# Graph layer and quantised FFN: edges ranked by tile, stacked halves of the neighbours' z, and x1's statistics from a row sum and a sum of squares

## The chip, the cores and the metric

One core of one Trainium2 chip. The metric is the device time of one execution in microseconds (us). Before the change the median of 3 runs is 1425.52 us (1425.22 to 1426.66).

## The reference, cut to what matters

There are N = 10000 nodes with D = 1024 numbers each, and 2500 drawn edges beside one self loop per node.

```python
def layernorm(x): m, v = mean(x), var(x); return (x - m) / sqrt(v + eps)

# graph layer
h    = layernorm(x) @ W.T + b
norm = deg[row] ** -0.5 * deg[col] ** -0.5
x    = x + segment_sum(norm[:, None] * h[col], row)

# FFN, its activations quantised to int8 by the 0.995 quantile of |.|, its weights ternary
h    = (layernorm(x) - mean) * rsqrt(var + 1e-5) * ln_g + ln_b
h    = gelu(qlinear(h, w1))
x    = x + qlinear(h, w2)
```

The x behind the graph layer is called x1 here, h2 is the normalised x1 times ln_g plus ln_b.

## The kernel before, in words

The rows are cut into 79 tiles of 128 (the last has 16). The program has three blocks in time. **The first block** (function `prepare`, 0 to 71 us) ranks the edges: it finds the few edges that are not loops, sorts them by destination on VectorE, gives each a slot in a table, 128 slots for a *pair* of tiles, by one-hot compares and products on TensorE, and gathers the degrees. It also turns W and splits it into two fp16 parts, Whi and Wlo. **The second block** (function `layers`, 71 to 1052 us) makes x1 and h2 of all tiles and stores them. **The third** finds the quantile, does the FFN and writes the result.

In the second block a tile goes through these stations, on five engines that hand over by semaphores, one per station:

- SyncE (SP) loads x (line 224), and stores x1 (772) and h2 (782). GpSimd gathers the neighbours' rows of x, once per pair of tiles (183 to 190).
- VectorE takes the row's mean and variance by two BN_STATS and a BN_AGGR (228 to 230), for a tile and, once per pair, for the gathered rows; it also compares the slots' keys with a row of numbers, which gives a selection matrix `hit` of 128 slots x 256 rows (250). ScalarE takes the root (269), VectorE makes the coefficients (236 to 239).
- ScalarE makes z of the tile's own rows in fp32 (`own_z`, 276), and z of the neighbours twice, in fp32 (284) and rounded to fp16 (286, the high half); GpSimd subtracts to have the low half in fp16 (298).
- TensorE turns z over into PSUM (`turn_over`): for each of eight chunks of 128 columns a transposition of the own z (316) and, added to it, two selection products of the neighbours' high and low half with `hit` (317, 318).
- ScalarE rounds the turned y to fp16 (292), VectorE takes the rest (264), and TensorE multiplies both with W in three combinations, 48 products of 512 columns (883).
- VectorE adds: x1 = product x degree factor + x (942). Then x1's mean and variance as above, its root on ScalarE (269), VectorE's two coefficients (956, 957).
- ScalarE normalises x1 into `hs` (831), GpSimd multiplies by ln_g (805) and adds ln_b (807): h2. ScalarE takes |h2| (840) and counts what lies above a bracket of the quantile (855). VectorE *keeps* candidates for the quantile: a masking pass (925), the 8 largest of a row (927) and a copy of them (928).

The order of the work is written out by hand. `steps_over` runs k from -1 upward, and every engine has its own function `step(k)`, so that one step holds work of several tiles. VectorE's is

```python
x_stats(k+2); g_stats(k+3) if k+3 is even       # with the compare for hit
x1(k-1)                                         # line 942
x_coef(k+2); g_coef(k+3) if even
stats of x1(k-1); y_low(k+1)
coefficients of x1(k-1)                         # waits for ScalarE's root
keep(k-3)
```

ScalarE's step is: roots of x(k+2) and of the neighbours (k+3), `y_high(k+1)`, `own_z(k+2)`, `neighbours_z(k+3)` if even, root of x1(k-1), normalise x1(k-1), |h2|(k-2), count. TensorE's is `turn_over(k+1)`, product of tile k. GpSimd's is the subtraction (k+3, if even), the gather of the next pair but one, then ln_g and ln_b of tile k-1. SyncE's is the store of x1(t), the load of x(t+4), the store of h2(t-1). A step with neighbours and one without alternate. Steps 0 to 7 are written out, in steps 8 to 11 a second keep pass is done for the sampled first four tiles, steps 8 to 71 run in hardware loops of four steps, the rest is written out again.

Of the kernel before, what the change touches and what calls it, by code (L numbers as in the profile page):

```python
# [50 lines left out]
GC = PAIRS * P  # L51

# [67 lines left out]
def build(nc, x_in, src_in, dst_in, w_in, b_in, lng_in, lnb_in, w1_in, w2_in, out):  # L120
# [42 lines left out]
    iota_two = sb(lay, "iota_two", [P, PAIRS, 2], BF16)  # L163
# [4 lines left out]
    edge_key = sb(lay, "edge_key", [P, PAIRS])  # L168
# [11 lines left out]
    def gather(pool, t, table=None):  # L180
# [7 lines left out]
        if table:  # L188
# [7 lines left out]
    rows_a, rows_b = sb(mid, "rows_a", [P, 7, D]), sb(mid, "rows_b", [P, 8, D])  # L196
# [6 lines left out]
    bst = {n: sb(mid, "bst_" + n, [P, 12]) for n in "xge"}  # L203
    mv = {n: sb(mid, "mv_" + n, [P, 4, 2]) for n in "xge"}
# [8 lines left out]
             "x1_stats_ready x1_std_ready x1_coef_ready h0_ready h1_ready h2_ready abs_ready kept "  # L213
# [65 lines left out]
    def neighbours_z(act, t):  # L279
# [5 lines left out]
        after(act, S["turned"], t.t - 2)  # L285
# [16 lines left out]

    def turn_over(pe, t):
# [3 lines left out]
        pe.wait_ge(S["g_high_ready"], j + 1)  # L307
        pe.wait_ge(S["g_low_ready"], j + 1)
# [4 lines left out]
        for d in range(DC):  # L313
# [3 lines left out]
            nc.tensor.matmul(o, zghi[:, t.po, dd], sel, start=False, stop=False)  # L317
            last = nc.tensor.matmul(o, zglo[:, t.po, dd], sel, start=False, stop=True)  # L318
# [5 lines left out]
    with ExitStack() as c:  # L324
# [8 lines left out]
        few_parts = sb(c, "few_parts", [EP, 4, CK], I32)  # L333
        group = sb(c, "group", [EP, CK], BF16)
        two = sb(c, "two", [EP, 5, CK, 2], BF16)
        base_two = sb(c, "base_two", [EP, PAIRS, 2], BF16)
# [41 lines left out]
        with nc.Block() as block:  # L378
# [124 lines left out]
            def _(dve):  # L503
# [136 lines left out]
                for d in range(3):  # L640
                    low(d)
# [1244 lines left out]
```

## Time and profile before

| what | before |
|---|---|
| median of 3 runs | 1425.52 us (1425.22 to 1426.66) |
| the profiled execution | 1426.75 us |
| its span in the profile | 1425.0 us |
| mean granted TensorE clock | 0.896 of full speed |
| TensorE busy | 1151.1 us (81%) |
| VectorE busy | 1219.7 us (86%) |
| ScalarE busy | 738.1 us (52%) |
| GpSimd busy | 632.0 us (44%) |
| chain that ended last | DMA 9%, no engine over 1% |

The span is the time from the first to the last instruction of the profiled execution; what lies around it is 1.75 us there. Busy shares are means over all three blocks. In the profile's forty slices TensorE is at 9 tenths or more from the second slice to the thirtieth, that is through the second block, and VectorE there is at 7 to 9. The chain that ended last speaks of the end of the third block alone. The second block must therefore be read from the timeline of each engine.

### The profile page before, as it was taken

Reading aid. Unit: us, or ns where it says so; the run is one execution under the profiler, and the core shown is the slowest. Engines: PE = TensorE matmul, PEld = TensorE weight load, DVE = VectorE, ACT = ScalarE, POOL = GpSimd, SP = SyncE. Lnnn points to the kernel's source line nnn. Section 1 sums busy time; section 2 is a strip of 40 time slices with the busy share of each in tenths; the row PEclk is TensorE's granted clock in tenths of the full one; section 3 lists DMA queues with packets and bytes.
Section 4 is the critical chain, followed back from the end, with each engine's and each line's share of the span. In section 5 each row is a group of like instructions: output and inputs, shape, how many; then the busy total and the mean of one; then the engine's idle time right before and its main releaser. Section 6 shows DMA issues by size and latency. Waiting matters only on the chain. (4 is left out here: it accounts for less than half of the span.)

```text
span 1425.0 us, 24883 instructions
## 1 busy us (share of the span) xinstructions
PE 1151.1 (81%) x7484; PEld 634.4 (45%) x7484; DVE 1219.7 (86%) x2601; ACT 738.1 (52%) x973; POOL 632.0 (44%) x394
## 2 busy tenths in 40 slices
PE   1699999999999999999999999999911888223322
PEld 1555554555555555555555555555501666110000
DVE  8777799999899998988898889888757899778877
ACT  7455555565656566665666665656420899200000
POOL 1244654656565656565565656565423233000000
PEclk9899999999999999999999999999965899655555
DMA  3334434444444444444444444443229998429999
GB/s 150 105 104 148 148 119 147 162 147 153 143 157 150 156 145 156 148 152 140 162 148 147 162 147 162 147 161 120 89 84 411 391 374 338 177 95 414 410 395 398
DMA packets 77577, 273.14 MB, mean 192 GB/s; under 512 B 11068, under 2 KB 11076, under 8 KB 77540
## 3 DMA queue, kind: packets, MB, share of 16 engines
q1 hardware_dynamic: 59236, 210.74, 41.5%
q10 hardware_dynamic: 11264, 40.97, 7.0%
q0 software_dynamic: 7040, 21.00, 4.7%
q8 instruction: 17, 0.28, 0.1%
q14 instruction: 20, 0.16, 0.0%
HBM read 149.74 MB, written 122.92 MB: 191 GB/s over the span
## 5 line engine op out<-in xcount | busy, mean ns | idle before, releaser
L883 PE MATMUL prod<-Whi,yhi 128*128 128x512 f16 x1264 | 377.0, 380 | 2.8 <-PEq L378 2.8
L883 PE MATMUL prod<-Wlo,yhi 128*128 128x512 f16 x1264 | 377.1, 380 | 0.0
L883 PE MATMUL prod<-Whi,ylo 128*128 128x512 f16 x1264 | 376.4, 379 | 0.0
L805 POOL TENSOR_TENSOR rows_b<-rows_b,lng 128x1024 f32<-128x1024 f32 x79 | 188.8, 2390 | 102.7 <-ACT rows_b L831 101.9
L298 POOL TENSOR_TENSOR rows_b<-rows_a,rows_b 128x1024 f16<-128x1024 f32 x40 | 85.2, 2130 | 260.2 <-ACT rows_b L286 253.5
L807 POOL TENSOR_TENSOR rows_b<-rows_b,lnb 128x1024 f32<-128x1024 f32 x79 | 188.4, 2385 | 6.2
L883 PEld LDWEIGHTS prod<-Wlo,yhi 128*128 128x128 f16 x1264 | 124.0, 98 | 149.9 <-issue 1.3
L883 PEld LDWEIGHTS prod<-Whi,ylo 128*128 128x128 f16 x1264 | 123.9, 98 | 149.9 <-issue 1.5
L883 PEld LDWEIGHTS prod<-Whi,yhi 128*128 128x128 f16 x1264 | 120.6, 98 | 133.5 <-issue 3.5
L316 PE MATMUL zT<-ident,rows_a 128*128 128x128 f32 x632 | 149.1, 280 | 5.0 <-ACT rows_a L276 3.1
L925 DVE SCALAR_TENSOR_TENSOR mask<-rows_b,brk 128x1024 f32<-128x1024 f32 (+1 forms) x75 | 150.7, 2010 | 1.9 <-ACT rows_b L840 1.9
L318 PE MATMUL zT<-hit,rows_b 128*128 128x128 f16 x632 | 139.5, 221 | 0.0
L317 PE MATMUL zT<-hit,rows_b 128*128 128x128 f16 x632 | 139.5, 221 | 0.0
L831 ACT ACTIVATE rows_b<-x,cf_e 128x1024 f32<-128x1024 f32 x79 | 98.1, 1242 | 65.3 <-DVE cf_e L957 65.3
L1823 PE MATMUL o_po<-w2T,o_q 64*128 64x512 bf16 x158 | 45.1, 613 | 105.4 <-DVE o_q L1849 105.4
L942 DVE SCALAR_TENSOR_TENSOR x<-prod,dout,rows_a 128x1024 f32<-128x1024 f32 x79 | 101.1, 1280 | 32.0 <-PE prod L883 27.8
L292 ACT ACTIVATE yhi<-zT 128x1024 f16<-128x1024 f32 x79 | 80.2, 1016 | 80.2 <-PE zT L318 80.2
L276 ACT ACTIVATE rows_a<-rows_a,cf_x 128x1024 f32<-128x1024 f32 x79 | 97.8, 1237 | 43.9 <-DVE cf_x L239 43.5
L927 DVE MAX8 top<-mask 128x8 f32<-128x1024 f32 (+1 forms) x79 | 97.0, 1228 | 7.1
L264 DVE TENSOR_TENSOR ylo<-zT,yhi 128x1024 f16<-128x1024 f32 x79 | 94.6, 1198 | 5.5 <-ACT yhi L292 5.5
L316 PEld LDWEIGHTS zT<-ident,rows_a 128*128 128x128 f32 x632 | 89.4, 142 | 14.9 <-issue 6.0
L1559 ACT ACTIVATE x_resident<-h_pT,h_pos 128x1024 bf16<-128x1024 bf16 x79 | 85.8, 1106 | 17.3 <-PE h_pT L1517 15.8
(303 smaller groups left out, 1893.1 us busy)
## 6 DMA issues: line engine op xcount, KB each, us to landing
rows_a<-in_x SPq DMA_DIRECT2D x78, 512.0 KB, 4.5
x_rows<-x SPq DMA_DIRECT2D x78, 512.0 KB, 2.9
h_rows<-rows_b SPq DMA_DIRECT2D x78, 512.0 KB, 4.9
x_resident<-h_rows SPq DMA_DIRECT2D x78, 512.0 KB, 5.4
x_resident<-x_rows SPq DMA_DIRECT2D x40, 512.0 KB, 14.7
out_rows<-x_resident ACTq DMA_DIRECT2D x40, 512.0 KB, 5.8
o_x<-x_rows SPq DMA_DIRECT2D x38, 512.0 KB, 6.4
out_rows<-o_x ACTq DMA_DIRECT2D x38, 512.0 KB, 6.7
```

The lines of the kernel that those rows point to most:

```text
L264: nc.vector.tensor_tensor(ylo[:, t.odd, :], zT[t.odd][:, :], yhi[:, t.odd, :], ALU.subtract)\
L276: nc.scalar.activation(z32[:, t.odd, :], xs[:, t.slot, :], ACT.Identity, bias=cf["x"][:, t.slot, 1:2], scale=cf["x"][:, t.slot, 0:1]).then ...
L316: nc.tensor.matmul(o, z32[:, t.odd, dd], ident[:, :], start=True, stop=False, is_transpose=True)
L317: nc.tensor.matmul(o, zghi[:, t.po, dd], sel, start=False, stop=False)
L318: last = nc.tensor.matmul(o, zglo[:, t.po, dd], sel, start=False, stop=True)
L805: nc.gpsimd.tensor_tensor(hs[:, b.slot, :], hs[:, b.slot, :], lng[:, :], ALU.mult).then_inc(S["h1_ready"], 1)
L807: nc.gpsimd.tensor_tensor(hs[:, b.slot, :], hs[:, b.slot, :], lnb[:, :], ALU.add).then_inc(S["h2_ready"], 1)
L831: nc.scalar.activation(hs[:, b.slot, :], x1[:, b.odd, :], ACT.Identity, bias=cf["e"][:, b.slot, 1:2], scale=cf["e"][:, b.slot, 0:1]).then_ ...
L883: last = nc.tensor.matmul(prod[t.odd][:, hh], y[:, t.odd, dd], W[:, d, hh], start=(d == 0 and y is yhi and W is Whi), stop=(d == DC - 1 an ...
L925: st.link(v.scalar_tensor_tensor(out=mask[0:rows, :], in0=v_in[0:rows, :], scalar=brk[0:rows, 1:2], in1=v_in[0:rows, :], op0=ALU.is_le, op ...
L927: st.link(v.max(top8[0:rows, t.slot, :], mask[0:rows, :]))
L942: v.scalar_tensor_tensor(out=x1[:, b.odd, :], in0=prod[b.odd][:, :], scalar=dout[:, bass.ds(b.t, 1)], in1=xs[:, b.slot, :], op0=ALU.mult, ...
```

## The change

Two things are changed in the second block, and the first block follows the first of them.

*The turn-over.* The edges of a pair are put into the table by tile: 64 slots for each tile of a pair, not 128 for both. The two fp16 halves of the neighbours' z are then laid under one another by four SBUF-to-SBUF transfers of 64 rows on SyncE's queue (`stack`), so that one tensor of 128 rows holds the high and the low half of one tile's 64 neighbours. TensorE's turn-over has one selection product per chunk instead of two. `hit` is made by two compares of 128 columns, as the keys of the two halves stand on different partitions for the two tiles.

*x1's statistics.* The pass that makes x1 also gives its row sum; a scalar instruction makes the negative mean of it. ScalarE sums the squares of x1 less its mean in a pass of its own and takes the root. The two BN_STATS and the BN_AGGR of x1 on VectorE go.

*First block.* The ranks come from a count by tile (80 columns, not 40) with 80 short products and a scan over 40 numbers, not over 1600; the keys of the halves are swapped across partitions by two products; the first pair's halves are stacked before the first turn-over.

```diff
@@ class and buffers
-    edge_key = sb(lay, "edge_key", [P, PAIRS])
+    edge_key = sb(lay, "edge_key", [P, PAIRS, 2])
-    rows_a, rows_b = sb(mid, "rows_a", [P, 7, D]), sb(mid, "rows_b", [P, 8, D])
+    rows_a, rows_b = sb(mid, "rows_a", [P, 9, D]), sb(mid, "rows_b", [P, 8, D])
+    zst = rows_a[:, 7:9, :].rearrange("p a d -> p (a d)").bitcast(F16).rearrange("p (o u d) -> p o u d", o=2, u=2)
+    stacked = [sem(mid, f"neighbours_stacked{i}") for i in range(2)]
@@ g_stats
-        nc.vector.tensor_scalar(hit[:, t.po, :], iota[:, :], edge_key[:, bass.ds(t.half, 1)], None, ALU.is_equal)\
-            .then_inc(S["hits_ready"], 1)
+        for u in range(2):
+            last = nc.vector.tensor_scalar(hit[:, t.po, u * P:(u + 1) * P], iota[:, 0:P],
+                                           edge_key[:, bass.ds(t.half, 1), u], None, ALU.is_equal)
+        last.then_inc(S["hits_ready"], 1)
@@ neighbours_z and neighbours_low
-        after(act, S["turned"], t.t - 2)
+        after(act, stacked[t.po], 64 * t.turn)
-        after(pool, S["turned"], t.t - 2)
+        after(pool, stacked[t.po], 64 * t.turn)
@@ SyncE's new function, in step(t) for t + 3 (if even) ahead of the store of x1(t)
+    def stack(sp, t):
+
+        o, upper_half, lower_half = t.po, slice(HALFP, P), slice(0, HALFP)
+        if not isinstance(t.i, int) or t.t > 2:
+            wait_alone(sp, S["turned"], t.t - 2)
+        wait_alone(sp, S["g_high_ready"], t.half + 1)
+        sp.dma_start(zst[lower_half, o, 0, :], zghi[lower_half, o, :]).then_inc(stacked[o], 16)
+        sp.dma_start(zst[upper_half, o, 1, :], zghi[upper_half, o, :]).then_inc(stacked[o], 16)
+        wait_alone(sp, S["g_low_ready"], t.half + 1)
+        sp.dma_start(zst[upper_half, o, 0, :], zglo[lower_half, o, :]).then_inc(stacked[o], 16)
+        sp.dma_start(zst[lower_half, o, 1, :], zglo[upper_half, o, :]).then_inc(stacked[o], 16)
@@ turn_over
-        pe.wait_ge(S["g_high_ready"], j + 1)
-        pe.wait_ge(S["g_low_ready"], j + 1)
+        pe.wait_ge(stacked[t.po], 64 * t.turn + 64)
-            nc.tensor.matmul(o, zghi[:, t.po, dd], sel, start=False, stop=False)
-            last = nc.tensor.matmul(o, zglo[:, t.po, dd], sel, start=False, stop=True)
+            last = nc.tensor.matmul(o, zst[:, t.po, t.odd, dd], sel, start=False, stop=True)
@@ prepare, the ranks
-                st.link(v.tensor_tensor_scan(run[:, :, :].rearrange("p t c -> p (t c)"), hg, hg, 0.0, ALU.add, ALU.max))
...
+                v.tensor_tensor(as_two(hot_t), by_two(iota16[0:EP, P:P + TG]).broadcast_to([EP, CK, PAIRS, 2]),
+                                edges_by(TG, TILE), ALU.is_equal).then_inc(s_grp, 1)
...
+                st.link(v.tensor_tensor_scan(place[:, 1, :], same[:, :], same[:, :], 0.0, ALU.mult, ALU.add))
...
+                for e in range(CK):
+                    nc.tensor.matmul(pcnt[0:EP, 0:TG], upper[:, :], hot_t[:, e, :], start=(e == 0), stop=(e == CK - 1))
...
+                for u, (own_half, other) in enumerate(((slice(0, HALFP), slice(HALFP, P)), (slice(HALFP, P), slice(0, HALFP)))):
+                    v.tensor_copy(edge_key[own_half, :, u], tab[own_half, 2, :])
+                    last = v.tensor_copy(edge_key[other, :, u], pcnt[other, 184:184 + PAIRS])
@@ layers, ScalarE's step
-                        root(act, "e", "x1_stats_ready", "x1_std_ready", b, b.t + 1, 1.0 + EPS_LN, eps_xx)
+                        act.wait_ge(S["x1_mean_ready"], b.t + 1)
+                        nc.scalar.activation(junk_sq[:, :], x1[:, b.odd, :], ACT.Square, bias=less_mean[:, s],
+                                             accum_out=squares[:, s]).then_inc(S["x1_squares_ready"], 1)
+                        act.wait_ge(S["x1_squares_ready"], b.t + 1)
+                        nc.scalar.activation(std["e"][:, s], squares[:, s], ACT.Sqrt, bias=eps_xx[:, 0:1],
+                                             scale=(1.0 + EPS_LN) / D).then_inc(S["x1_std_ready"], 1)
@@ layers, VectorE's step
-                                               in1=xs[:, b.slot, :], op0=ALU.mult, op1=ALU.add).then_inc(S["x1_ready"], 1)
+                                               in1=xs[:, b.slot, :], op0=ALU.mult, op1=ALU.add,
+                                               accum_out=total[:, b.slot:b.slot + 1]).then_inc(S["x1_ready"], 1)
-                        stats(st, "e", x1[:, b.odd, :], b.slot, "x1_stats_ready")
+                        v.tensor_scalar(less_mean[:, b.slot:b.slot + 1], total[:, b.slot:b.slot + 1], -1.0 / D, None, ALU.mult)\
+                            .then_inc(S["x1_mean_ready"], 1)
```

What this moves on two engines, in the order in which the program issues it:

ScalarE, a step with neighbours of the second block, before (`std_x`, `std_g` and `std_e` are the roots for x, the neighbours and x1; `yhi` is the turned y; `rows_a`, `rows_b` hold z, `hs` and |h2|):

```order
L292 ACTIVATE yhi<-zT 128x1024 [waits multiplied,turned]
L276 ACTIVATE rows_a<-rows_a,cf_x 128x1024 [waits turned,x_coef_ready]
L284 ACTIVATE rows_a<-xg,cf_g 128x1024 [waits g_low_ready,g_coef_ready]
L286 ACTIVATE rows_b<-xg,cf_g 128x1024 [waits turned]
L269 ACTIVATE std_e<-mv_e,eps_xx 128x1 [waits x1_stats_ready]
L831 ACTIVATE rows_b<-x,cf_e 128x1024 [waits h2_stored0,x1_coef_ready]
```

The same step after the change:

```order
L297 ACTIVATE yhi<-zT 128x1024 [waits multiplied,turned]
L281 ACTIVATE rows_a<-rows_a,cf_x 128x1024 [waits turned,x_coef_ready]
L289 ACTIVATE rows_a<-xg,cf_g 128x1024 [waits g_low_ready,g_coef_ready]
L291 ACTIVATE rows_b<-xg,cf_g 128x1024 [waits neighbours_stacked0]
L858 ACTIVATE junk_squares,x_squares<-x,x_less_mean 128x1024 [waits x1_mean_ready]
L861 ACTIVATE std_e<-x_squares,eps_xx 128x1 [waits x1_squares_ready]
L865 ACTIVATE rows_b<-x,cf_e 128x1024 [waits h2_stored0,x1_coef_ready]
```

The pass with the squares stands between the z passes and the root of x1, and the root waits for it; the fp16 half of the neighbours waits for the stacks of the pair before last.

VectorE, a step without neighbours, before, from the x1 pass on (`neg_scale` and `cf` are coefficients):

```order
L942 SCALAR_TENSOR_TENSOR x<-prod,dout,rows_a 128x1024 [waits h0_ready,x1_stored1,multiplied]
L236 RECIPROCAL rcp_x<-std_x 128x1 [waits x_std_ready]
L237 TENSOR_SCALAR cf_x<-rcp_x,own 128x1 [waits layers_dve_steps]
L238 TENSOR_SCALAR neg_scale<-rcp_x,own 128x1
L239 TENSOR_SCALAR cf_x<-mv_x,neg_scale,own 128x1 [waits layers_dve_steps]
L228 BN_STATS bst_e<-x 128x6 [waits x1_ready]
L229 BN_STATS bst_e<-x 128x6
L230 BN_AGGR mv_e<-bst_e 128x2 [waits layers_dve_steps]
L264 TENSOR_TENSOR ylo<-zT,yhi 128x1024 [waits multiplied,y_high_ready]
L956 RECIPROCAL cf_e<-std_e 128x1 [waits x1_std_ready]
```

The same step after the change:

```order
L976 SCALAR_TENSOR_TENSOR x,x_total<-prod,dout,rows_a 128x1024 [waits h0_ready,x1_stored1,multiplied]
L239 RECIPROCAL rcp_x<-std_x 128x1 [waits x_std_ready]
L240 TENSOR_SCALAR cf_x<-rcp_x,own 128x1 [waits layers_dve_steps]
L241 TENSOR_SCALAR neg_scale<-rcp_x,own 128x1
L242 TENSOR_SCALAR cf_x<-mv_x,neg_scale,own 128x1 [waits layers_dve_steps]
L985 TENSOR_SCALAR x_less_mean<-x_total 128x1 [waits x1_ready]
L269 TENSOR_TENSOR ylo<-zT,yhi 128x1024 [waits multiplied,y_high_ready]
L992 RECIPROCAL cf_e<-std_e 128x1 [waits x1_std_ready]
```

Three instructions on x1 have become one of one column, which stands at the same place, behind the coefficients of the next tile. SyncE's queue, after the change, in a step before the hardware loop that stacks a pair (the transfer of 227 is the load of x, as 224 before):

```order
L314 DMA rows_a<-rows_b 64x1024 [waits g_high_ready,turned]
L315 DMA rows_a<-rows_b 64x1024
L317 DMA rows_a<-rows_b 64x1024 [waits g_low_ready]
L318 DMA rows_a<-rows_b 64x1024
L799 DMA x_rows<-x 128x1024 [waits x1_ready]
L227 DMA rows_a<-in_x 128x1024 [waits x1_ready]
L809 DMA h_rows<-rows_b 128x1024 [waits h2_ready]
```

The four transfers stand ahead of the store of x1, the load of x and the store of h2, which are the whole of the queue's step before.

## Rows read from the trace of the kernel before

**Rows 1.** TensorE's timeline, one tile (start us, us, engine line operation, [idle before <-releaser]).
```profile
710.48 0.27 PE L316 MATMUL zT<-ident,rows_a 128*128 128x128 f32 x1
710.59 0.22 PE L317 MATMUL zT<-hit,rows_b 128*128 128x128 f16 x1
712.29 0.59 PE L883 MATMUL prod<-Whi,yhi 128*128 128x512 f16 x2
724.46 0.59 PE L883 MATMUL prod<-Whi,yhi 128*128 128x512 f16 x2
```

**Rows 2.** VectorE's timeline, the x1 passes of tiles 5, 11, 31, 75 and 78.
```profile
145.94 1.28 DVE L942 SCALAR_TENSOR_TENSOR x<-prod,dout,rows_a 128x1024 f32<-128x1024 f32 x1 [2.70 <-PE prod L883]
230.44 1.28 DVE L942 SCALAR_TENSOR_TENSOR x<-prod,dout,rows_a 128x1024 f32<-128x1024 f32 x1 [0.24 <-issue]
470.16 1.28 DVE L942 SCALAR_TENSOR_TENSOR x<-prod,dout,rows_a 128x1024 f32<-128x1024 f32 x1 [0.23 <-issue]
1003.20 1.27 DVE L942 SCALAR_TENSOR_TENSOR x<-prod,dout,rows_a 128x1024 f32<-128x1024 f32 x1
1037.38 1.28 DVE L942 SCALAR_TENSOR_TENSOR x<-prod,dout,rows_a 128x1024 f32<-128x1024 f32 x1 [4.08 <-PE prod L883]
```

**Rows 3.** VectorE's timeline, the steps that begin at 470.16 and at 481.56.
```profile
472.23 0.68 DVE L228 BATCH_NORM_STATS2 bst_e<-x 128x6 f32<-128x512 f32 x1
473.74 1.20 DVE L264 TENSOR_TENSOR ylo<-zT,yhi 128x1024 f16<-128x1024 f32 x1
474.85 0.15 DVE L956 RECIPROCAL cf_e<-std_e 128x1 f32<-128x1 f32 x1
475.17 1.28 DVE L925 SCALAR_TENSOR_TENSOR mask<-rows_b,brk 128x1024 f32<-128x1024 f32 x1
481.09 0.54 DVE L250 TENSOR_SCALAR hit<-iota,edge_key 128x256 f16<-128x256 f32 x1
481.56 1.27 DVE L942 SCALAR_TENSOR_TENSOR x<-prod,dout,rows_a 128x1024 f32<-128x1024 f32 x1
487.78 2.83 DVE L925 SCALAR_TENSOR_TENSOR mask<-rows_b,brk 128x1024 f32<-128x1024 f32 x1
```

**Rows 4.** ScalarE's timeline, the same two steps.
```profile
472.43 1.24 ACT L276 ACTIVATE rows_a<-rows_a,cf_x 128x1024 f32<-128x1024 f32 x1 [1.25 <-DVE cf_x L239]
473.86 0.29 ACT L269 ACTIVATE std_e<-mv_e,eps_xx 128x1 f32<-128x1 f32 x1 [0.19 <-DVE mv_e L230]
477.75 1.15 ACT L855 ACTIVATE junk_layers<-rows_b,nhigh 128x1024 bf16<-128x1024 f32 x1 [0.19 <-ACT rows_b L840]
478.81 0.19 ACT L855 ACTIVATION_READ_ACCUMULATOR junk_layers<-rows_b,nhigh  x1
483.73 1.24 ACT L276 ACTIVATE rows_a<-rows_a,cf_x 128x1024 f32<-128x1024 f32 x1 [1.33 <-DVE cf_x L239]
484.87 1.23 ACT L284 ACTIVATE rows_a<-xg,cf_g 128x1024 f32<-128x1024 f32 x1
```

**Rows 5.** GpSimd's timeline, the same two steps.
```profile
479.13 2.36 POOL L807 TENSOR_TENSOR rows_b<-rows_b,lnb 128x1024 f32<-128x1024 f32 x1
487.39 2.13 POOL L298 TENSOR_TENSOR rows_b<-rows_a,rows_b 128x1024 f16<-128x1024 f32 x1 [5.91 <-ACT rows_b L286]
```

**Rows 6.** VectorE's timeline near the end of the second block.
```profile
1043.57 0.08 DVE L928 DVE_READ_ACCUMULATOR cand<-top 128x1 f32 x1
1043.57 2.21 DVE L925 SCALAR_TENSOR_TENSOR mask<-rows_b,brk 128x1024 f32<-128x1024 f32 x1
```

**Rows 7.** The timeline of the first block, VectorE and TensorE.
```profile
12.34 3.49 DVE L556 TENSOR_TENSOR_SCAN G<-G 125x1600 bf16<-125x1600 bf16 x1
64.78 0.45 PE L316 MATMUL zT<-ident,rows_a 128*128 128x128 f32 x1 [1.84 <-POOL rows_b L298]
```

**Rows 8.** The page's DMA issues, SyncE (out<-in, queue, count, KB, median us to landing).
```profile
x_rows<-x SPq DMA_DIRECT2D x78, 512.0 KB, 2.9
```

**Rows 9.** Instructions by line, ScalarE (count, busy us, mean ns, idle before).
```profile
L445 ACT ACT_TABLE_LOAD x1 | 1.3, 1283 | 0.0
```

More of the change, by code:

```diff
@@ L332, in build @@
         lost = sb(c, "lost", [EP, 2])
[L333 to L336, printed above, removed]
+        few_parts = sb(c, "few_parts", [EP, 6, CK], I32)
+        same = sb(c, "same", [EP, CK])
+        place = sb(c, "place", [EP, 2, CK])
+        two = sb(c, "two", [EP, 6, CK, 2], BF16)
+        base16 = sb(c, "base16", [EP, TG], F16)
         hot_lo = rows_a[0:EP, :, :].rearrange("p k d -> p (k d)").bitcast(BF16)[:, 0:EC * P].rearrange("p (c t) -> p c t", t=P)
@@ L394, in _ @@
                 sp.dma_start(dis_dram.rearrange("(p t) a -> p (t a)", t=TILES), dis8[:, :]).then_inc(s_tab, 16)
+                stack(sp, Tile(0, 0))
                 sp.wait_ge(s_tab, 16)
@@ L471, in fill_table, with swap_halves @@
                     last.then_inc(s_slots, 1)
+                def swap_halves():
+                    pe.wait_ge(s_at, 2)
+                    for lo, hi in ((0, HALFP), (HALFP, P)):
+                        last = nc.tensor.matmul(pcnt[lo:lo + HALFP, 184:184 + PAIRS], identf[:, P - hi:P - lo], tab[:, 2, :],
+                                                start=True, stop=True)
+                    last.then_inc(s_slots, 1)
                 def turn_w(d):
@@ L497, in _ @@
                 fill_table()
-                for d in range(2, DC):
+                turn_w(2)
+                swap_halves()
+                for d in range(3, DC):
                     turn_w(d)
@@ L580, in _ @@
                 dve.wait_ge(s_off, 1)
-                st.link(v.scalar_tensor_tensor(out=base_two[:, :, :], in0=twice(pcnt[0:EP, 0:PAIRS]), scalar=-1.0,
-                                               in1=twice(ends[:, 0, 0:PAIRS]), op0=ALU.add, op1=ALU.subtract))
-                st.link(v.tensor_tensor(as_two(run[:, :, :]), as_two(run[:, :, :]),
-                                        base_two[:, :, :].unsqueeze(2).broadcast_to([EP, PAIRS, CK // 2, 2]), ALU.add))
-                st.link(v.tensor_tensor(run[:, :, :], run[:, :, :], hot_g[:, :, :], ALU.mult))
-                for n in (20, 10, 5, 2):
-                    m = 2 * n if n != 2 else 4
-                    st.link(v.tensor_tensor(run[:, 0:n, :], run[:, 0:n, :], run[:, m - n:m, :], ALU.add))
-                st.link(v.tensor_tensor(run[:, 0, :], run[:, 0, :], run[:, 1, :], ALU.add))
-                v.tensor_tensor(two[:, RANK, :, :], twice(run[:, 0, :]), twice(run[:, 4, :]), ALU.add).then_inc(s_rank, 1)
-                v.tensor_reduce(small[:, 6:7], pcnt[:, 48:49 + PAIRS], AX, ALU.max).then_inc(s_rank, 1)
+                st.link(v.tensor_copy(base16[:, :], pcnt[0:EP, 0:TG]))
+                st.link(v.tensor_tensor(run[:, :, :], hot_t[:, :, :], base16[:, :].unsqueeze(1).broadcast_to([EP, CK, TG]), ALU.mult))
+                for n in (40, 20, 10):
+                    st.link(v.tensor_tensor(run[:, :, 0:n], run[:, :, 0:n], run[:, :, n:2 * n], ALU.add))
+                st.link(v.tensor_reduce(place[:, 1, :], run[:, :, 0:10], AX, ALU.add))
+                v.tensor_tensor(two[:, RANK, :, :], twice(place[:, 0, :]), twice(place[:, 1, :]), ALU.add).then_inc(s_rank, 1)
+                v.tensor_reduce(small[:, 6:7], pcnt[:, TG:2 * TG + 1], AX, ALU.max).then_inc(s_rank, 1)
                 v.tensor_tensor(as_two(hot_c), by_two(iota16[0:EP, 64:64 + PAIRS]).broadcast_to([EP, CK, PAIRS // 2, 2]),
@@ L723, in build @@
         x1 = sb(c, "x1", [P, 2, D])
+        junk_sq = sb(c, "junk_squares", [P, D], BF16)
+        total, less_mean, squares = (sb(c, "x1_" + n, [P, 4]) for n in ("total", "less_mean", "squares"))
         vsam = sb(c, "vsam", [P, SAMPLE, D])
@@ L770, in step @@
                     rows, dst = place(t)
+                    e = t.plus(3)
+                    if e.odd == 0 and e.within(0, TILES):
+                        stack(sp, e)
                     after(sp, S["x1_ready"], t.t + 1)
@@ L782, in store_h2 @@
                     sp.dma_start(h2_dram[dst, :], hs[0:rows, t.slot, :]).then_inc(h2_out[t.slot], 16)
+                stack(sp, Tile(0, 2))
                 for k in range(4):
@@ L981, in bracket @@
                     v.engine_nop().then_inc(S["bracket_ready"], 1)
-                per = (2 * 4 + 2) + 4 + 2 * 4 + 2 * 2 + 2 * 4
+                per = (1 * 4 + 2) + 4 + 2 * 4 + 2 * 2 + 2 * 4
                 def late(k):
```

86 lines of the change are left out of this document (41 added, 45 removed).

## The prediction, made before the changed kernel had run

> **What bounds the kernel now.** I read the profile in this order: the timeline of TensorE in one tile, the passes that make x1 (line 942) through the whole second block, then one round of VectorE, ScalarE and GpSimd together.
>
> [Rows 1] are TensorE. A tile takes 724.46 - 712.29 = 12.17 us, with no gap. Of these the eight chunks of the turn-over take 712.29 - 710.48 = 1.81 us, 0.226 each; the transposition takes 0.11 of a chunk, so the two selection products take 0.056 each. The other 10.36 us are the product with W. Four tiles are 48.66 us.
>
> [Rows 2] are the x1 passes of tiles 5, 11, 31, 75 and 78. Tile 5 waits 2.70 us for TensorE. From tile 11 to 31 there is no such wait in these rows: 470.16 - 230.44 = 239.72 us for 20 tiles, 47.94 per four, which is faster than TensorE's 48.66. VectorE is behind there (four tiles have an extra keep pass) and catches up at its own speed. So the trace shows what VectorE's ring takes when nothing else holds it: **47.9 us per four tiles, only 0.7 below TensorE**. From tile 11 to 75 it is 772.76 us, 48.30 per four.
>
> [Rows 3 to 5] show what the ring is made of. A step starts at its x1 pass, S. VectorE makes the coefficients of the next tile, ScalarE uses them for z (line 276), in every second step also for the neighbours (lines 284 and 286), then takes the root of x1's variance (269); VectorE needs that root before the mask (925). In the step without neighbours (S = 470.16) the root is done at 473.86 + 0.29 = 474.15, before VectorE asks at 474.85: no wait. In the step with neighbours (S = 481.56) the mask is issued at 487.78 and lasts 2.83 instead of 1.28: it ends 1.08 us after GpSimd's subtraction (487.39 + 2.13), so that subtraction, not the root, sets its end.
>
> **The change part by part.**
>
> *Turn-over.* One selection product per chunk goes: 8 x 0.056 = 0.45 us a tile, 11.72 instead of 12.17, 46.86 per four. That is below the ring's 47.9, so from here on the ring is the bound wherever it is not made shorter, and only part of the 35 us in 79 tiles can be had.
>
> *x1's statistics.* VectorE loses two passes and an aggregate per tile, 473.74 - 472.23 = 1.51 us [rows 3], and gains one scalar instruction. But ScalarE gains a pass of the form of line 855, 1.06 us and then 0.19 for its accumulator [rows 4], between z and the root, and VectorE waits for the root.
> - Step without neighbours: z is issued at 472.43; a following pass starts 1.14 later (483.73 to 484.87), so the square starts at 473.57, its sum is read by 474.82. The root then waits for its own engine's sum. No row shows that wait; from below it costs 0, and from above 0.19, as the pass of line 855 waits for the one of 840 on the same engine [rows 4]; I take 0.15, near that row. With the root's 0.29 and a few hundredths to VectorE the reciprocal stands at 475.30, against 474.85: **+0.45**, from +0.30 to +0.49.
> - Step with neighbours: z, two neighbour passes, square, root put the mask at about S + 7.6, but GpSimd's subtraction still ends at S + 7.96, since everything ahead of it stands as before. **+0**. The 1.5 us that VectorE sheds turn into waiting in both steps.
> - Hits: two compares of 128 columns for one of 256. The first still waits for GpSimd's addition (479.13 + 2.36 [rows 5]; the compare at 481.09 lasts 0.54 for that reason, rows 3). The second adds 0.08, between 0 and 0.15.
> - The row sum of the x1 pass: its read-out starts together with the next instruction elsewhere (both at 1043.57 [rows 6]), so 0.02 per tile; bounds 0 and the read-out's own 0.08.
>
> Per pair of tiles: 0.45 + 0.08 + 2 x 0.02 = **0.57 us**, bounds 0.33 and 0.82. Four tiles: 47.92 + 1.14 = 49.06, bounds 48.6 and 49.6 (47.92 is the 47.94 above, taken over the whole stretch from 11 to 41).
>
> A page speaks against the row sum. The mask pass has two fp32 inputs in SBUF and lasts 1.28 [rows 3], no longer than x1's 1.27 with one input in PSUM; by these rows nothing doubles. The Trainium skill (Vector Engine (DVE) Microarchitecture Reference, Points that are easy to get wrong) says such a pass with two SBUF sources that aren't bf16 runs at half speed, with no port left for the accumulator's read-out. By that rule the mask should already be slow, and the trace does not agree; what a summing x1 pass does, no run here shows, and it is a rival below.
>
> *Second block, summed.* Up to tile 6 TensorE is the bound: seven shorter turn-overs, 7 x 0.45 = -3.1. Tiles 6 to 11: 2.5 pairs, +1.4. Tiles 11 to 75: 16 x (49.06 - 48.30) = **+12.2** (bounds +4.5 and +20). Tiles 75 to 78: there are no new loads or neighbours, VectorE is free, and before it waited for TensorE three times: 1037.38 - 1003.20 = 34.18. Now TensorE is ahead until z of tile 78, ready 3.5 us after x1 of tile 75 (472.43 - 470.16 to its start, 1.24 the pass); a turn-over of 1.36 (1.81 - 0.45) and two products of 10.36 follow, 25.8 with the hand-overs: **-8.4**. After the last x1 pass +0.2 for the longer chain. Together +2.3.
>
> *Stacking.* Four transfers of 64 rows per pair, issued by SyncE. SyncE's queue holds x1's store and x's load behind them, but those wait for the x1 pass one step later anyway. In the loop z's low half ends at S + 8, the stack is there by S + 12, and the pair's first turn-over waits for an own z of the next step, at about S + 16: 0, and the margin is 4 us. ScalarE and GpSimd wait for stacks two pairs back: 0.
>
> *First block.* The first turn-over starts at 64.78, released by GpSimd's subtraction [rows 7]. Now transfers lie between: 2.9 us from issue to landing (x1's stores [rows 8], four times larger, the nearest row) and one hand-over more like the 0.19 of [rows 4]: +3.1, bounds +1.5 and +5. That turn-over loses eight products, each up to twice the 0.056 (its transposition lasts 0.45, not 0.27): -0.9. The ranking of the edges changes: the scan over 1600 numbers (3.49 us [rows 7]) goes; a compare becomes twice as wide, and so do a product and the sums behind it; 80 short matmuls run beside the next large compare. I take an estimate of -1.0, between the whole scan less a microsecond (-2.5) and half a microsecond more than before (+0.5). The swapped keys fall in the wait for the gathered rows, 0. Sum **+1.2**, bounds -1 and +3.
>
> *All:* +2.3 + 1.2 = **+3.5 us**. The third block is untouched. The profiled execution took 1426.75 (span 1425.0), the median is 1425.52; the sum on the execution gives 1430.2, on the median **1429.0**. About 0.2% (2.85 us) is what a measurement of this kernel can tell from no change. The bounds taken together give -6.5 and +14: 1419 to 1440.
>
> **The rivals.**
> - *TensorE stays the bound* (faster). If the ring got below 46.9 us per four tiles, the kernel would gain 78 x 0.45 = 35, less the 1.2: about 1392. For it: VectorE sheds 1.5 us a tile, and VectorE is busy in nearly every row. Against it: the ring's last wait in one step is GpSimd, in the other it becomes the root. Chance 0.10.
> - *The summing x1 pass delays what stands behind it* (slower). Place: between line 942 and the reciprocal for the next coefficients, in every step. Each 0.1 us there is 0.4 per four tiles, 6.4 us by tile 75, and 0.5 before. At 0.2 the kernel takes about 1442. It decides from 0.1 upward. Chance 0.07.
> - *Half speed for that pass.* The pass of 1.28 [rows 2] would take about 1.07 more, an estimate, as a fixed part of it does not double, in each of 64 tiles of the ring and some ten others: about 1510. This is the price of the page's rule above. Chance 0.02.
> - *The new function makes ScalarE reload its table.* One load is 1.28 us [rows 9]; two in each of 79 tiles: +203, 1630. The order of the changed program has three loads, as before. The Trainium skill (ScalarE: Activation LUTs, What ACT_TABLE_LOAD costs) gives 2.66 us for a switch with its drain, and names no set that holds both functions; by it the rival would be +420. Chance 0.01.
>
> **How the numbers follow.** The ring case has 0.80, 1429, its own range 1420 to 1438. Of it 0.08 lies below 1422.7, 0.34 within 0.2%, 0.38 above. With the rivals: faster 0.08 + 0.10 = 0.18, same 0.34, slower 0.38 + 0.10 = 0.48. The range 1419 to 1440 leaves out the first rival, the last two, half of the second and the ring case's ends, about 0.2.
>
> **What would show it.** In the changed profile: TensorE at 46.9 us per four tiles where it runs free, and waiting for z (line 281) in the loop; x1 passes 49.1 us apart per four tiles from tile 12 on, none of them waiting for TensorE between tiles 12 and 75; VectorE idle before the reciprocal of line 992, 1.5 to 2 us in one step and 3 in the other; the mask of the step with neighbours still ending 1.1 us after GpSimd's subtraction; 25.8 us from x1 of tile 75 to that of 78. I am wrong if the x1 passes come closer than 48.3 per four tiles, or if TensorE still has no waits.

## The result, and the profile after

The changed kernel takes 1416.29 us (median of 5, 1415.79 to 1419.77), before 1425.52 us. The ratio is 0.9943, with a 95% interval of 0.9929 to 0.9958: faster by 0.57%. The profiled execution took 1418.03 us with a span of 1416.3, 8.7 us less than the span before. The forecast was 3.5 us more.

The busy times of the page, of the changed kernel:

```profile
PE 1127.2 (80%) x6934; PEld 600.9 (42%) x6934; DVE 1076.4 (76%) x2565; ACT 830.2 (59%) x1131; POOL 630.4 (45%) x393
```

TensorE is down by 24 us, VectorE by 143, ScalarE up by 92. The time moved by 9. What these engines gave and took has therefore nearly all become waiting; the stretches tell where. The passes that make x1, of tiles 0, 11, 75 and 78 (VectorE's timeline of the changed kernel):

```profile
84.65 1.28 DVE L976 SCALAR_TENSOR_TENSOR x<-prod,dout,rows_a 128x1024 f32<-128x1024 f32 x1
228.14 1.28 DVE L976 SCALAR_TENSOR_TENSOR x<-prod,dout,rows_a 128x1024 f32<-128x1024 f32 x1 [0.24 <-issue]
1006.83 1.27 DVE L976 SCALAR_TENSOR_TENSOR x<-prod,dout,rows_a 128x1024 f32<-128x1024 f32 x1
1032.53 1.28 DVE L976 SCALAR_TENSOR_TENSOR x<-prod,dout,rows_a 128x1024 f32<-128x1024 f32 x1 [4.17 <-PE prod L917]
```

Before, the x1 pass of tile 0 was

```profile
85.17 1.28 DVE L942 SCALAR_TENSOR_TENSOR x<-prod,dout,rows_a 128x1024 f32<-128x1024 f32 x1
```

Together with [rows 2] these give the table. The pass of tile 6 stood at 160.38 before and stands at 157.20 now; the last lines of the table are taken from the start of VectorE's last pass over a tile (the 8 largest, line 927 before) and of the third block's first instruction (1050.41 and 1059.44 before, 1045.47 and 1051.28 now).

| stretch | before | after | change | forecast |
|---|---|---|---|---|
| start to x1 of tile 0 | 85.17 | 84.65 | -0.5 | +1.2 |
| x1 of tile 0 to 6 | 75.21 | 72.55 | -2.7 | -3.1 |
| x1 of tile 6 to 11 | 70.06 | 70.94 | +0.9 | +1.4 |
| x1 of tile 11 to 75 | 772.76 | 778.69 | +5.9 | +12.2 |
| x1 of tile 75 to 78 | 34.18 | 25.70 | -8.5 | -8.4 |
| x1 of tile 78 to VectorE's last pass | 13.03 | 12.94 | -0.1 | +0.2 |
| to the third block's first instruction | 9.03 | 5.81 | -3.2 | 0 |
| third block | | | -0.6 | 0 |

The signs of the middle lines are as forecast: the front and the tail are shorter, the loop is longer. The step from the second block to the third, and the third block itself, were forecast at 0. All of this compares one profiled execution with one.

**The ring.** VectorE's timeline of the changed kernel, a step without neighbours (from 471.74) and one with (from 483.60):

```profile
471.74 1.28 DVE L976 SCALAR_TENSOR_TENSOR x<-prod,dout,rows_a 128x1024 f32<-128x1024 f32 x1 [0.23 <-issue]
472.94 0.08 DVE L976 DVE_READ_ACCUMULATOR x<-prod,dout,rows_a 128x1 f32 x1
472.94 0.16 DVE L239 RECIPROCAL rcp_x<-std_x 128x1 f32<-128x1 f32 x1
...
476.75 0.16 DVE L992 RECIPROCAL cf_e<-std_e 128x1 f32<-128x1 f32 x1 [1.66 <-ACT std_e L861]
477.08 1.28 DVE L959 SCALAR_TENSOR_TENSOR mask<-rows_b,brk 128x1024 f32<-128x1024 f32 x1
...
483.02 0.65 DVE L254 TENSOR_SCALAR hit<-iota,edge_key 128x128 f16<-128x128 f32 x2
483.60 1.27 DVE L976 SCALAR_TENSOR_TENSOR x<-prod,dout,rows_a 128x1024 f32<-128x1024 f32 x1
...
490.77 0.16 DVE L992 RECIPROCAL cf_e<-std_e 128x1 f32<-128x1 f32 x1 [3.09 <-ACT std_e L861]
491.10 1.56 DVE L959 SCALAR_TENSOR_TENSOR mask<-rows_b,brk 128x1024 f32<-128x1024 f32 x1
```

The summing x1 pass lasts what it lasted, its read-out starts together with the next instruction, and that one starts 1.20 us after the start of the pass, as it did before (470.16 to 471.36). VectorE then idles 1.66 us before the reciprocal in the one step and 3.09 in the other, each time for ScalarE's root. Together with [rows 3]: the reciprocal stands at S + 5.01 and not S + 4.69; in the step with neighbours the mask ends at 492.66, S + 9.06, where it was S + 9.05. ScalarE's timeline, the same two steps:

```profile
474.01 1.24 ACT L281 ACTIVATE rows_a<-rows_a,cf_x 128x1024 f32<-128x1024 f32 x1 [1.27 <-DVE cf_x L242]
475.17 1.14 ACT L858 ACTIVATE junk_squares<-x,x_less_mean 128x1024 bf16<-128x1024 f32 x1
476.21 0.19 ACT L858 ACTIVATION_READ_ACCUMULATOR junk_squares<-x,x_less_mean 128x1 f32 x1
476.43 0.30 ACT L861 ACTIVATE std_e<-x_squares,eps_xx 128x1 f32<-128x1 f32 x1
...
489.19 1.13 ACT L858 ACTIVATE junk_squares<-x,x_less_mean 128x1024 bf16<-128x1024 f32 x1
490.23 0.19 ACT L858 ACTIVATION_READ_ACCUMULATOR junk_squares<-x,x_less_mean 128x1 f32 x1
490.44 0.29 ACT L861 ACTIVATE std_e<-x_squares,eps_xx 128x1 f32<-128x1 f32 x1
```

The sum is read out by 476.40 and the root starts at 476.43: the root waits 0.03 us, not the 0.15 taken. GpSimd's timeline, the same steps:

```profile
481.05 2.35 POOL L835 TENSOR_TENSOR rows_b<-rows_b,lnb 128x1024 f32<-128x1024 f32 x1
489.45 2.13 POOL L303 TENSOR_TENSOR rows_b<-rows_a,rows_b 128x1024 f16<-128x1024 f32 x1 [6.05 <-ACT rows_b L291]
```

The subtraction ends at 491.58; the mask that stands beside it ends 1.08 us later, where [rows 3, 5] give 1.09 for before. The addition ends at 483.40, and x1 follows 0.20 later, where it was 0.07 (481.49 to 481.56): the second compare costs 0.13. The same difference stands where no instruction of GpSimd is near: the two compares last 0.43 us at 212.54 of the changed kernel, the one 0.30 at 214.90 of the kernel before.

TensorE's timeline, the start of a turn-over in the loop, with its wait for the own z (line 281):

```profile
719.08 0.30 PE L332 MATMUL zT<-ident,rows_a 128*128 128x128 f32 x1 [0.86 <-ACT rows_a L281]
719.22 0.22 PE L333 MATMUL zT<-hit,rows_a 128*128 128x128 f16 x1
```

One selection product per chunk has gone, and TensorE now has waits in the loop, where it had none.

**First block.** The scan, and what lies ahead of the first turn-over (the timeline of the changed kernel):

```profile
12.96 0.24 DVE L581 TENSOR_TENSOR_SCAN place<-same 125x40 f32<-125x40 f32 x1
...
60.22 2.11 POOL L303 TENSOR_TENSOR rows_b<-rows_a,rows_b 128x1024 f16<-128x1024 f32 x1 [7.16 <-issue]
62.35 0.46 SPq L317 DMA_DIRECT2D rows_a<-rows_b  x1
62.86 0.60 SPq L318 DMA_DIRECT2D rows_a<-rows_b  x1
...
65.31 0.45 PE L332 MATMUL zT<-ident,rows_a 128*128 128x128 f32 x1 [4.68 <-issue]
```

GpSimd's subtraction before:

```profile
62.42 2.11 POOL L298 TENSOR_TENSOR rows_b<-rows_a,rows_b 128x1024 f16<-128x1024 f32 x1 [6.76 <-issue]
```

The subtraction ends at 62.33, where it ended at 64.53; it is 2.2 us earlier with the new ranking. Of this 0.54 stands ahead of VectorE's first instruction (4.39 in place of 4.93), as GpSimd no longer writes a row of numbers that the old ranking compared with. From there to the turn-over 2.98 us pass instead of 0.25: the stacks. The page's DMA issues have the stacks with

```profile
rows_a<-rows_b SPq DMA_DIRECT2D x160, 128.0 KB, 2.4
```

that is 2.4 us to landing.

**Between the blocks.** All engines pass a branch over a fallback that is not needed, and meet behind it. The branch of TensorE (instructions by line, the branch alone: count, duration in ns, start), of the kernel before:

```profile
L1030 PEldq COMPARE_BRANCH  x1: 3776/3776/3776, 1055.3 to 1055.3; - x1
```

and of the changed kernel:

```profile
L1066 PEldq COMPARE_BRANCH  x1: 367/367/367, 1050.4 to 1050.4; - x1
```

Before, the other engines are through by 1055.9 and TensorE at 1059.1, 3.2 us behind them; now the last is VectorE, at 1051.0. One branch, 3.78 us against 0.37, makes the whole 3.2 us. (The experiments count this gap from the end of VectorE's last instruction of the block: 7.6 us before, 4.4 now.)

### The profile page after: what moved, and what is told of

It is laid out like the page before. It is cut to its first block and busy times, and to the rows that moved or that the text cites. A ratio compares the mean times of both kernels' runs of the same rounds, so it can differ in the third digit from the quotient of the medians.

```text
span 1416.3 us, 24094 instructions
## 1 busy us (share of the span) xinstructions
PE 1127.2 (80%) x6934; PEld 600.9 (42%) x6934; DVE 1076.4 (76%) x2565; ACT 830.2 (59%) x1131; POOL 630.4 (45%) x393
## 5 line engine op out<-in xcount | busy, mean ns | idle before, releaser
L992 DVE RECIPROCAL cf_e<-std_e 128x1 f32<-128x1 f32 x79 | 12.9, 164 | 181.9 <-ACT std_e L861 181.9
L332 PE MATMUL zT<-ident,rows_a 128*128 128x128 f32 x632 | 118.6, 281 | 31.4 <-ACT rows_a L281 26.7
L333 PE MATMUL zT<-hit,rows_a 128*128 128x128 f16 x632 | 113.3, 221 | 0.0
L959 DVE SCALAR_TENSOR_TENSOR mask<-rows_b,brk 128x1024 f32<-128x1024 f32 (+1 forms) x75 | 104.7, 1396 | 1.9 <-ACT rows_b L874 1.9
L858 ACT ACTIVATE junk_squares<-x,x_less_mean 128x1024 bf16<-128x1024 f32 x79 | 89.6, 1134 | 6.7 <-DVE x_less_mean L985 6.7
```

Of the source, the lines that this page charges most:

```text
L332: nc.tensor.matmul(o, z32[:, t.odd, dd], ident[:, :], start=True, stop=False, is_transpose=True)
L333: last = nc.tensor.matmul(o, zst[:, t.po, t.odd, dd], sel, start=False, stop=True)
L858: nc.scalar.activation(junk_sq[:, :], x1[:, b.odd, :], ACT.Square, bias=less_mean[:, s], accum_out=squares[:, s]).then_inc(S["x1_squares_r ...
L959: st.link(v.scalar_tensor_tensor(out=mask[0:rows, :], in0=v_in[0:rows, :], scalar=brk[0:rows, 1:2], in1=v_in[0:rows, :], op0=ALU.is_le, op ...
```

## The experiments

My theory after the result: in the second block the ring decides (x1 pass, ScalarE's squares and root, normalising, GpSimd's two passes, compare, x1 pass), the squares make it longer, and TensorE's shorter turn-over pays only where the ring does not hold it. The rival: VectorE's shorter work is what made the kernel faster, by whatever way.

### The turn-over alone (stack_stats)

```diff
-                        nc.scalar.activation(junk_sq[:, :], x1[:, b.odd, :], ACT.Square, bias=less_mean[:, s],
-                                             accum_out=squares[:, s]).then_inc(S["x1_squares_ready"], 1)
...
+                        root(act, "e", "x1_stats_ready", "x1_std_ready", b, b.t + 1, 1.0 + EPS_LN, eps_xx)
...
-                        v.tensor_scalar(less_mean[:, b.slot:b.slot + 1], total[:, b.slot:b.slot + 1], -1.0 / D, None, ALU.mult)\
+                        stats(st, "e", x1[:, b.odd, :], b.slot, "x1_stats_ready")
```

> The change to the turn-over alone: edges by tile, stacked halves, one selection product per chunk, two compares; x1's mean and variance by BN_STATS and BN_AGGR on VectorE as before the change. Theory of the ring (the changed kernel is held by the chain x1 pass, ScalarE's pass and root, normalising, GpSimd, compare, and the squares lengthened it): the step without neighbours goes back from 11.86 us to about 11.5 (11.40 before, plus 0.13 for the second compare), four tiles from 48.71 to about 48.1, so x1 of tile 75 follows that of tile 11 by about 770 us instead of 778.7; about 1408 us. Rival (VectorE's load counts: 1.4 us of passes are given back to it in every tile): slower than the changed kernel, 1430 us or more.

Measured 1407.69 us, ratio to before 0.9874 (0.9857 to 0.9890). x1 of tiles 11 and 75:

```profile
227.75 1.28 DVE L968 SCALAR_TENSOR_TENSOR x<-prod,dout,rows_a 128x1024 f32<-128x1024 f32 x1 [0.24 <-issue]
996.65 1.26 DVE L968 SCALAR_TENSOR_TENSOR x<-prod,dout,rows_a 128x1024 f32<-128x1024 f32 x1
```

768.90 us for 64 tiles, four tiles at 48.08 once the start is over; the steps without neighbours 11.52 and 11.44 us in turn. The ring's forecast holds in each number: giving VectorE 1.4 us per tile back makes the kernel 8.6 us *faster*.

### The squares alone (squares_alone)

The change to x1's statistics on the turn-over and the edges of before.

```diff
 on the kernel before
-                        root(act, "e", "x1_stats_ready", "x1_std_ready", b, b.t + 1, 1.0 + EPS_LN, eps_xx)
+                        nc.scalar.activation(junk_sq[:, :], x1[:, b.odd, :], ACT.Square, bias=less_mean[:, s],
+                                             accum_out=squares[:, s]).then_inc(S["x1_squares_ready"], 1)
...
-                        stats(st, "e", x1[:, b.odd, :], b.slot, "x1_stats_ready")
+                        v.tensor_scalar(less_mean[:, b.slot:b.slot + 1], total[:, b.slot:b.slot + 1], -1.0 / D, None, ALU.mult)\
```

> The change to x1's statistics alone, on the turn-over, edges and first block of the kernel before. Theory of the ring: the step without neighbours becomes 0.33 us longer, four tiles 48.6 us where VectorE is behind instead of 47.92, and TensorE's 48.66 elsewhere; tile 11 to 75 about 777 us instead of 772.8, the last tiles as before (34.2 us from 75 to 78): about 1430 us. Rival (VectorE's shorter work lets the kernel run at TensorE's pace): 1425.5 us or less. Between VectorE's last pass of the second block and the first instruction of the third 7.6 us, as before, if that gap goes with TensorE's code, which is that of the kernel before.

Measured 1427.34 us, ratio 1.0011 (1.0002 to 1.0021). x1 of tiles 11, 75 and 78:

```profile
233.32 1.28 DVE L950 SCALAR_TENSOR_TENSOR x<-prod,dout,rows_a 128x1024 f32<-128x1024 f32 x1 [0.24 <-issue]
1011.36 1.27 DVE L950 SCALAR_TENSOR_TENSOR x<-prod,dout,rows_a 128x1024 f32<-128x1024 f32 x1
1040.28 1.28 DVE L950 SCALAR_TENSOR_TENSOR x<-prod,dout,rows_a 128x1024 f32<-128x1024 f32 x1 [4.18 <-PE prod L891]
```

778.04 us from 11 to 75 is the longer ring (the step without neighbours 11.73 in place of 11.40). Four tiles take 48.66, which is TensorE's own pace too, so the pace alone does not tell the two apart; that no x1 pass from tile 11 to 76 waits for TensorE does. And from 75 to 78 it takes 28.92, not 34.18: TensorE had run ahead, and the tail gave 5.3 us back. I had missed that. From the first x1 pass to the last the squares cost 0.7 us (952.95 against 952.21). The rival falls here too: with the root where it is, 1.4 us less per tile on VectorE buy nothing. TensorE's branch lasts as before, with the code of before on that engine:

```profile
L1040 PEldq COMPARE_BRANCH  x1: 3796/3796/3796, 1058.1 to 1058.1; - x1
```

In the profiled execution, which at 1429.70 us is the slowest of the ten, the x1 pass of tile 0 also comes 2.2 us later than before, although the first block is but for one merged semaphore that of before. Of this 0.9 us are there when GpSimd's first subtraction starts (63.31 against 62.42); why is open. Most of the rest goes with TensorE's clock: in the product of tile 0, which starts at 72.1 here and at 71.1 before, two instructions take 1.06 us at a granted clock of 0.50 (1.2 GHz) and 0.59 at 1.00 (2.4 GHz), and the clock rises between 77 and 78 us here, between 74 and 75 before. So the first line of the table above can differ by a microsecond or two from run to run.

### The squares ahead of z (squares_early)

```diff
 in VectorE's step, directly behind the x1 pass
+                        v.tensor_scalar(less_mean[:, b.slot:b.slot + 1], total[:, b.slot:b.slot + 1], -1.0 / D, None, ALU.mult)\
...
                     if f.within(0, TILES):
                         x_coef(dve, st, f)
 in ScalarE's step
+                    early_root = b.within(0, TILES) and (not edges)
+                    if early_root:
+                        squares_and_root(b)
                     if f.within(0, TILES):
                         own_z(act, f)
```

> The changed kernel, with x1's mean taken directly behind the x1 pass, and in steps without neighbours the pass with the squares and the root ahead of the next tile's own z on ScalarE. Theory of the ring: in these steps the root is done some 1.4 us earlier, and normalising, GpSimd's two passes and the compare that closes the step move with it; the step falls from 11.86 us to about 10.5, a pair to 22.8, below TensorE's 23.43, so TensorE is the bound with 46.9 us per four tiles in the loop; tile 11 to 75 about 750 us instead of 778.7, the last tiles 33.8 instead of 25.7; about 1393 us. Rival (the step without neighbours is held by something other than the root): no change, 1416 us.

Measured 1391.72 us, ratio 0.9764 (0.9748 to 0.9780). x1 of tiles 11, 75 and 78:

```profile
226.83 1.28 DVE L984 SCALAR_TENSOR_TENSOR x<-prod,dout,rows_a 128x1024 f32<-128x1024 f32 x1 [0.24 <-issue]
979.33 1.26 DVE L984 SCALAR_TENSOR_TENSOR x<-prod,dout,rows_a 128x1024 f32<-128x1024 f32 x1
1007.23 1.28 DVE L984 SCALAR_TENSOR_TENSOR x<-prod,dout,rows_a 128x1024 f32<-128x1024 f32 x1 [4.17 <-PE prod L925]
```

ScalarE's timeline in a step without neighbours (from 698.33):

```profile
699.84 1.15 ACT L854 ACTIVATE junk_squares<-x,x_less_mean 128x1024 bf16<-128x1024 f32 x1 [0.51 <-DVE x_less_mean L989]
700.90 0.18 ACT L854 ACTIVATION_READ_ACCUMULATOR junk_squares<-x,x_less_mean 128x1 f32 x1
701.12 0.30 ACT L857 ACTIVATE std_e<-x_squares,eps_xx 128x1 f32<-128x1 f32 x1
701.32 1.23 ACT L281 ACTIVATE rows_a<-rows_a,cf_x 128x1024 f32<-128x1024 f32 x1
```

and VectorE's reciprocal and mask behind it:

```profile
701.76 0.15 DVE L1000 RECIPROCAL cf_e<-std_e 128x1 f32<-128x1 f32 x1
702.08 1.56 DVE L967 SCALAR_TENSOR_TENSOR mask<-rows_b,brk 128x1024 f32<-128x1024 f32 x1
```

The root is done by 701.42, before VectorE asks, and this step falls to 10.5 us. 752.50 us from 11 to 75; four tiles 47.04. The forecast had 46.9 with TensorE as the bound. It was not yet: no x1 pass between tiles 6 and 76 waits for TensorE, and 27.90 us from 75 to 78, where TensorE needs 33.8 (the next run), say that it was ahead, so the ring, at 47.04, still was the bound. The ring itself was forecast at 22.8 us a pair and takes 23.5: the other step without neighbours falls only to 10.9, and the two steps with neighbours grow by 0.23 each, to 12.58 and 13.06. That is as much as the mean, now taken ahead of the next tile's coefficients, puts their reciprocal back (708.82 to 710.25, 1.43 us after the start of the x1 pass and not 1.20).

### The squares ahead of z in every step (squares_first_always)

```diff
 against squares_early
-                    early_root = b.within(0, TILES) and (not edges)
+                    early_root = b.within(0, TILES) and (True)
```

> As squares_early, but with the squares and the root ahead of the own z in every step, those with neighbours too. Theory of the ring: in the loop TensorE is the bound already (740 of 740 us busy from 245 to 985 us in squares_early), so nothing changes there: 47.06 us per four tiles; between tiles 6 and 11, where VectorE has a second keep pass and TensorE waits, the root of the step with neighbours comes 3 us earlier and the mask no longer stands beside GpSimd's subtraction, so that stretch falls from 69.9 us towards 65: about 1388 us. Rival (the neighbours' z, and with it GpSimd's subtraction and the stacks, comes about half a microsecond later and this lengthens the step): 1392 us or more, and TensorE waits for stacks or z.

Measured 1382.56 us, ratio 0.9695 (0.9678 to 0.9711): faster than both kernels, and than expected. VectorE's x1 passes of tiles 11, 75 and 78, and of a step in the loop the mask and an x1 pass:

```profile
221.98 1.28 DVE L984 SCALAR_TENSOR_TENSOR x<-prod,dout,rows_a 128x1024 f32<-128x1024 f32 x1 [0.24 <-issue]
...
500.50 3.07 DVE L967 SCALAR_TENSOR_TENSOR mask<-rows_b,brk 128x1024 f32<-128x1024 f32 x1
...
519.85 1.28 DVE L984 SCALAR_TENSOR_TENSOR x<-prod,dout,rows_a 128x1024 f32<-128x1024 f32 x1 [2.08 <-PE prod L925]
...
965.23 1.28 DVE L984 SCALAR_TENSOR_TENSOR x<-prod,dout,rows_a 128x1024 f32<-128x1024 f32 x1 [2.43 <-PE prod L925]
...
999.03 1.28 DVE L984 SCALAR_TENSOR_TENSOR x<-prod,dout,rows_a 128x1024 f32<-128x1024 f32 x1 [4.17 <-PE prod L925]
```

From tile 6 to 11 it takes 64.26 us (70.94 in the changed kernel), from 11 to 75 743.25, and x1 waits for TensorE again, 2.08 us and 2.43. The ring alone runs at 45.9 us per four tiles while it catches up (tiles 15 to 27); from tile 29 on x1 waits for TensorE, and TensorE's 46.9 hold it. My expectation for the loop (no change) fell with its ground: 740 of 740 us busy in squares_early was no proof that TensorE was the bound, as the ends of products are modelled. The rival (a later subtraction) fell too. The mask of 3.07 us no longer stands beside the subtraction; it stands beside GpSimd's addition of ln_b and ends 1.08 us behind that (503.57 and 502.49):

```profile
500.13 2.36 POOL L835 TENSOR_TENSOR rows_b<-rows_b,lnb 128x1024 f32<-128x1024 f32 x1
```

What this costs comes out of slack: the x1 pass at 519.85 still waits 2.08 us for TensorE. Not run was this order with BN_STATS and BN_AGGR on VectorE, so of the 25.1 us between stack_stats and this kernel it is not shown how much is the order alone and how much VectorE's shorter work, once the root is out of its way.

### The branch (longer_code, more_products)

```diff
                 for k in range(HI, TILES):
                     step(Tile(0, k))
+                for _ in range(76):
+                    pe.nop(nofuse=True)
```

> The changed kernel, with 76 no-operations on TensorE behind its last product of the second block, where it is idle, so that the branch over the unused fallback stands as far into TensorE's program as in the kernel before. Theory that the 3.2 us gained between second and third block come from where TensorE's code lies: the gap from VectorE's last pass of the second block to the first instruction of the third goes from 4.4 to about 7.6 us, with TensorE's arrival behind the branch the last by over 2 us; about 1419.5 us. Rival (the gap depends on the stores or on the state of the engines): gap 4.4 us, 1416.3 us.

Measured 1416.49 us, gap as in the changed kernel. It tells nothing: no row of its profile shows these no-operations, and it has as many instructions as that of the changed kernel (24094). So with products, each of them two instructions, a weight load and a multiplication:

```diff
+                for _ in range(38):
+                    nc.tensor.matmul(zT[0][:, 0:P], Whi[:, 0, 0:P], hit[:, 0, 0:P], start=True, stop=True)
```

> The changed kernel with 38 short products of no use behind TensorE's last product of the second block, so that as many instructions as in the kernel before stand ahead of TensorE's branch over the fallback (the no-operations of longer_code did not reach the chip: no row of the profile shows them). Theory that the gap goes with where the branch and its target lie in TensorE's code: the branch takes about 3.8 us as before, not 0.37, and the third block starts 3.3 us later, 7.6 us after VectorE's last pass. Rival (it goes with something else that differs, such as what TensorE did before): 0.37 us and a gap of 4.4.

A single execution, 1422.83 us. TensorE's timeline and its branch:

```profile
1033.78 2.29 PE L951 MATMUL zT<-hit,Whi 128*128 128x128 f16 x38
```

```profile
L1068 PEldq COMPARE_BRANCH  x1: 3391/3391/3391, 1051.8 to 1051.8; - x1
```

The products end at 1036.1, long before the block does, and the branch behind them takes 3.39 us: TensorE arrives at 1055.3, the next last engine at 1052.4. The same work with more code ahead of the branch brings the wait back. The branch's rows in the other runs go with it: 0.37 us in all five kernels with the shorter turn-over and nothing added that shows in the profile, 3.8 in the two with the turn-over of before. A wait for code would fit: the page has two queues of kind instruction, q8 and q14, and in the three runs with the long branch each of them moves one block while it lasts (1055.3 to 1059.1 before); in the changed kernel neither moves any between 1047.0 and 1051.2. Which engine such a block is for no row says, so that stays an inference. The x1 pass of tile 0 stands 1.4 us later in this run than in the changed kernel (here too the clock rises about 77 us, in the changed kernel between 74 and 75), so the whole time of this one execution does not price the branch; the branch's row does.

## Why the prediction was wrong

The sign was wrong, and the time, 1416.29, lies 2.7 us below the range. The steps that failed are the size of the ring's lengthening (0.57 us a pair, measured 0.40) and a boundary between blocks that was put at nothing (measured -3.2); the first block's terms add to it. Step by step:

- **What bounds the kernel: right.** The ring, at 47.9 us per four tiles without other waits, 0.7 below TensorE. After the change x1 passes are 48.7 apart per four tiles from tile 12 to 75, none of them waits for TensorE, TensorE waits for z, VectorE idles before line 992 for 1.66 and 3.09 us, the mask ends 1.08 us after the subtraction.
- **Turn-over, front and tail: right.** TensorE's four tiles come to 46.9 where it holds the pace (squares_first_always); -2.7 and -8.5 us against -3.1 and -8.4.
- **The ring's lengthening: mechanism right, two terms too large and one too small.** Forecast 0.57 us per pair, 49.06 for four tiles; measured 48.71 in place of 47.92, that is 0.40 per pair: +0.46 and +0.37 in the two steps without neighbours, +0.02 and -0.06 in those with. The root's wait for its own engine's sum was taken at 0.15 from a wait of another kind; it is 0.03, which takes the reciprocal to +0.32 and not +0.45; in the other of the two steps without neighbours it is +0.24 (4.92 us behind the x1 pass, 4.68 before). The row sum is 0, not 0.04. The second compare is 0.13, more than the 0.08 taken. The 0.40 lies within the bounds that were given, 0.33 and 0.82. From tile 11 to 75 that is +5.9 us, not +12.2: the largest part of the miss, 6.3 us, and by itself enough to turn the sum of +3.5 to -2.8.
- **First block: the ranking's gain too small.** It was taken at -1.0, in the middle between two guesses; it is -2.2. The stacks cost 2.73 where 3.1 was taken. -0.5, not +1.2, a line that moves by a microsecond or two with the time at which the clock rises.
- **Not in the sum: the code.** The third block was called untouched. Its work is, but it starts 3.2 us earlier against VectorE's last pass, as TensorE's branch ahead of it takes 0.37 us and not 3.78; with 76 instructions more ahead of the branch, more_products has 3.39 again. By itself this takes the time from inside the range (1419.5) to below it.
- **The rivals.** TensorE did not stay the bound, as 1392 would have needed; but the two kernels that shorten the ring took 1392 and 1383. In the changed kernel the row sum delayed nothing, and the x1 pass did not run at half speed: 1.28 us with the accumulator ([rows 2] before). So the Trainium skill's rule (Vector Engine (DVE) Microarchitecture Reference, Points that are easy to get wrong) decides nothing for this pass, whose one source is PSUM. ScalarE loads three tables, as before.

The sum was one of large terms of both signs, 12.2 against 8.4 and 3.1, so that a third of the largest was more than the total. The range was made from bounds of the single terms and was right to hold most of this; what it did not hold was a boundary between blocks that was taken as fixed.

## What to carry to other kernels

An engine that sheds work gains nothing if it then waits for the same chain; cost a moved computation by where its result is waited for, and place it early enough for that: behind z, the squares cost 9.8 us from tile 11 to 75 (778.69 against 768.90 without them); directly behind x1, the same instructions made a kernel that takes 33.7 us less (1416.29 to 1382.56). A tail behind a loop gives back what a faster engine had run ahead; add both before taking the sign. Here a count of instructions on one engine moved a branch's cost by 3 us, so compare the steps between blocks as well as the blocks.

## What was not expected of the hardware

- TensorE's branch over code that is not run: 0.37 us in five programs, 3.8 in two with more code ahead of it; with 76 instructions added to one of the five it is 3.4 (one execution).
- ScalarE's root behind its own engine's accumulator read waits 0.03 us beyond the read-out's 0.19, whereas a full pass that reads what the pass before it wrote waits 0.19 ([rows 4]).
- A row sum on the pass that reads PSUM is free as long as the next instruction does not read it: the read-out of 0.08 us starts together with that instruction. Where the mean is taken from it at once (squares_early), what follows starts 0.23 us later.
